# Spread on GpSimd, one engine per image for the statistics, and a new order of turns and stores

## The edit

The spread product moves from VectorE to GpSimd, between the two scalings of the pair before. ScalarE measures the whole first image and nothing of the second; VectorE measures the second in 7 pieces, where it had 6. The turns of ScalarE, TensorE and VectorE are ordered anew: VectorE takes the pieces of pair n+2 in turn n (before, those of n+3), and the group sum on TensorE comes last in its turn. SyncE issues both second stores of pair n-1, then the loads of pair n+4 into the same buffer, then both first stores of pair n; before, the loads stood behind the first stores of pair n.

```diff
--- before.py
+++ after.py
@@ -41,18 +41,15 @@
     PKR = [(0, 28), (28, 56)]
     PKN = len(PKR)
 
-
     PIECE = 448
-    AN = PIECE
-    SPAN = [HW, AN]
-    DPIECES = (HW - AN) // PIECE
-    TUP = 1 + 2 * DPIECES
+    DPIECES = HW // PIECE
+    TUP = 2 * DPIECES
 
     JP = 2
     JN = HW // JP
     WP = W + 2
     TURNS = 4
-    assert CHUNKS == 7 and CHUNK <= 512 and AN + DPIECES * PIECE == HW and JP * JN == HW
+    assert CHUNKS == 7 and CHUNK <= 512 and DPIECES * PIECE == HW and JP * JN == HW
 
     x_v = x.rearrange("n c h w -> n c (h w)")
     out_v = out.rearrange("n c h w -> n c (h w)")
@@ -77,7 +74,7 @@
         pk = [sb(f"pk{i}", [C, H + 2, WP], F32R) for i in range(2)]
         bot = [sb(f"bot{i}", [O, HW], I16) for i in range(2)]
         botf = sb("botf", [O, HW], FP16)
-        junk = [sb(f"junk{i}", [C, SPAN[i]], BF16) for i in range(2)]
+        junk = sb("junk", [C, HW], BF16)
         tuples = [sb(f"tuples{i}", [C, TUP, 3]) for i in range(2)]
         chan = [sb(f"chan{i}", [C, 2, 3]) for i in range(2)]
         spread = sb("spread", [C, 2, CG, 3])
@@ -181,14 +178,13 @@
             for n in range(P + 1):
                 if there(n - 1):
                     store_first(n - 1, 1)
-                if there(n):
-                    store_second(n, 0)
-                    store_first(n, 0)
+                    store_second(n - 1, 1)
                 if n >= 1 and there(n + NB - 1):
                     load(n + NB - 1, 0)
                     load(n + NB - 1, 1)
                 if there(n):
-                    store_second(n, 1)
+                    store_first(n, 0)
+                    store_second(n, 0)
             for b in range(NB):
                 for h in range(2):
                     sp.wait_ge(stored[b][h], 16 * G * ((P - 1 - b) // NB + 1))
@@ -243,9 +239,22 @@
                     pool.tensor_scalar(part, part, xscale[:, h:h + 1], xbias[:, h:h + 1], ALU.mult, ALU.add)\
                         .then_inc(scaled, 1)
 
+            def spread_out(n):
+                if n >= 1:
+                    pool.wait_ge(summed, n)
+                pool.wait_ge(act_square, n + 1)
+                pool.wait_ge(chan_ready, n + 1)
+                pool.tensor_tensor(spread[:, :, :, :], chan[n % 2][:, :, :].unsqueeze(2).to_broadcast([C, 2, CG, 3]),
+                                   place[:, :].unsqueeze(1).unsqueeze(3).to_broadcast([C, 2, CG, 3]), ALU.mult)\
+                    .then_inc(spread_ready, 1)
+
+            pool.wait_ge(place_ready, 1)
+            spread_out(0)
             for n in range(P):
                 parameters(n)
                 scale(n, 0)
+                if there(n + 1):
+                    spread_out(n + 1)
                 scale(n, 1)
 
         @block.scalar
@@ -256,25 +265,21 @@
                     .then_inc(w_signed, 1)
                 act.activation(wraw[:, :], wraw[:, :], ACT.Abs, accum_out=wsum[:, :]).then_inc(w_signed, 1)
 
-            def tuple_of(n, h):
-
-                return chan[n % 2][:, 0, :] if h == 0 else tuples[n % 2][:, 0, :]
-
-            def mean(n, h):
+
+            def mean(n):
                 b = n % NB
                 if n >= 2:
                     act.wait_ge(spread_ready, n - 1)
                 if n >= 1:
-                    act.wait_ge(act_square, 2 * (n - 1) + h + 1)
-                act.wait_ge(x_loaded[b][h], 16 * (n // NB + 1))
-                act.activation(junk[h][:, :], xt[b][:, h, 0:SPAN[h]], ACT.Copy, scale=1.0 / SPAN[h],
-                               accum_out=tuple_of(n, h)[:, 1:2]).then_inc(act_mean, 1)
-
-            def squares(n, h):
-                b = n % NB
-                act.wait_ge(act_mean, 2 * n + h + 1)
-                act.activation(junk[h][:, :], xt[b][:, h, 0:SPAN[h]], ACT.Square, scale=-1.0,
-                               bias=tuple_of(n, h)[:, 1:2], accum_out=tuple_of(n, h)[:, 2:3]).then_inc(act_square, 1)
+                    act.wait_ge(act_square, n)
+                act.wait_ge(x_loaded[b][0], 16 * (n // NB + 1))
+                act.activation(junk[:, :], xt[b][:, 0, :], ACT.Copy, scale=1.0 / HW,
+                               accum_out=chan[n % 2][:, 0, 1:2]).then_inc(act_mean, 1)
+
+            def squares(n):
+                act.wait_ge(act_mean, n + 1)
+                act.activation(junk[:, :], xt[n % NB][:, 0, :], ACT.Square, scale=-1.0,
+                               bias=chan[n % 2][:, 0, 1:2], accum_out=chan[n % 2][:, 0, 2:3]).then_inc(act_square, 1)
 
             def sign(n, h):
                 act.wait_ge(group_ready, 2 * n + h + 1)
@@ -293,23 +298,19 @@
 
             act.wait_ge(const_ready, 1)
             for n in range(-3, P):
+                if there(n):
+                    second(n, 0)
                 if there(n + 2):
-                    mean(n + 2, 1)
-                if there(n + 1):
-                    sign(n + 1, 1)
-                if there(n + 2):
-                    squares(n + 2, 0)
-                    squares(n + 2, 1)
-                if there(n):
-                    second(n, 0)
+                    squares(n + 2)
                 if there(n + 3):
-                    mean(n + 3, 0)
+                    mean(n + 3)
                 if n == -3:
                     weights()
+                if there(n):
+                    second(n, 1)
                 if there(n + 2):
                     sign(n + 2, 0)
-                if there(n):
-                    second(n, 1)
+                    sign(n + 2, 1)
 
         @block.tensor
         def _(pe):
@@ -353,24 +354,22 @@
                 last.then_inc(top_ready, 1)
 
             for n in range(-2, P + 1):
-                if there(n):
-                    sums(n, 2)
+                if n == 0:
+                    pe.wait_ge(w_ready, 1)
+                if there(n):
+                    sums(n, 0)
+                    sums(n, 1)
                 if there(n - 1):
                     take_out(n - 1, 1)
                 if there(n):
+                    sums(n, 2)
                     sums(n, 3)
                     sums(n, 4)
-                if there(n + 2):
-                    sum_group(n + 2)
-                if there(n):
                     sums(n, 5)
                     take_out(n, 0)
                     sums(n, 6)
-                if n == -1:
-                    pe.wait_ge(w_ready, 1)
-                if there(n + 1):
-                    sums(n + 1, 0)
-                    sums(n + 1, 1)
+                if there(n + 2):
+                    sum_group(n + 2)
 
         @block.vector
         def _(dve):
@@ -379,7 +378,6 @@
                 dve.memset(pk[b][:, H + 1:H + 2, :].bitcast(F32), 0.0)
                 dve.memset(pk[b][:, 1:H + 1, 0:1].bitcast(F32), 0.0)
                 dve.memset(pk[b][:, 1:H + 1, WP - 1:WP].bitcast(F32), 0.0)
-                dve.memset(tuples[b][:, 0, 0:1], float(AN))
                 dve.memset(chan[b][:, 0, 0:1], float(HW))
                 last = dve.memset(chan[b][:, 1, 0:1], 1.0)
             last.then_inc(const_ready, 1)
@@ -409,21 +407,14 @@
                 b = n % NB
                 dve.wait_ge(x_loaded[b][1], 16 * (n // NB + 1))
                 for i in range(DPIECES):
-                    last = dve.bn_stats(tuples[n % 2][:, 1 + 2 * i:3 + 2 * i, :].rearrange("c k j -> c (k j)"),
-                                        xt[b][:, 1, AN + i * PIECE:AN + (i + 1) * PIECE])
+                    last = dve.bn_stats(tuples[n % 2][:, 2 * i:2 * i + 2, :].rearrange("c k j -> c (k j)"),
+                                        xt[b][:, 1, i * PIECE:(i + 1) * PIECE])
                 last.then_inc(pieces_done, 1)
 
             def channel_tuples(n):
                 dve.wait_ge(pieces_done, n + 1)
-                dve.wait_ge(act_square, 2 * (n + 1))
                 dve.bn_aggr(chan[n % 2][:, 1, 1:3], tuples[n % 2][:, :, :].rearrange("c k j -> c (k j)"))\
                     .then_inc(chan_ready, 1)
-                if n >= 1:
-                    dve.wait_ge(summed, n)
-                dve.wait_ge(chan_ready, n + 1)
-                dve.tensor_tensor(spread[:, :, :, :], chan[n % 2][:, :, :].unsqueeze(2).to_broadcast([C, 2, CG, 3]),
-                                  place[:, :].unsqueeze(1).unsqueeze(3).to_broadcast([C, 2, CG, 3]), ALU.mult)\
-                    .then_inc(spread_ready, 1)
 
             def group_mean(n):
                 if n >= 2:
@@ -464,27 +455,28 @@
                 dve.scalar_tensor_tensor(out=part, in0=bot[n % 2][:, lo:hi], scalar=oscale[:, 0:1], in1=part,
                                          op0=ALU.mult, op1=ALU.add).then_inc(bot_done, 1)
 
-            for n in range(-3, P + 1):
+            for n in range(-2, P + 1):
                 if there(n - 1):
-                    finish_second(n - 1, 1)
                     for_tensor(n - 1, 1)
-                if there(n + 1):
-                    pack(n + 1, 0)
+                if there(n + 2):
+                    pieces(n + 2)
                 if there(n - 1):
```

(16 more changed lines are left out.)

## The computation

```python
# x: (64, 128, 56, 56) f32; one convolution of 128 to 128 channels, 3x3
def _gn(v, G=32, eps=1e-5):            # group norm without affine, 4 channels a group
    ...
    return ((g - m) / jnp.sqrt(s + eps)).reshape(v.shape)

def _L0_conv_ref(x, weight, gamma, beta, bn_mean, bn_var):
    residual = x
    out = binary_activation(x)         # forward value: sign(x)
    out = binary_conv3x3(out, weight)  # weights: mean |w| of the output channel * sign(w), padding 1
    out = batchnorm_inference(out, gamma, beta, bn_mean, bn_var)
    return out + residual

x = x + _L0_conv_ref(_gn(x), ...)
```

## Where the time went without the edit

| what | value |
|---|---|
| median of 3 runs | 580.87 us (577.33 to 581.28) |
| profiled execution, its own time | 580.37 us |
| its span in the profile | 578.6 us |
| VectorE busy | 531.0 us (92%) |
| ScalarE busy | 498.0 us (86%) |
| TensorE busy | 495.9 us (86%) |
| GpSimd busy | 389.0 us (67%) |
| DMA moved | 206.57 MB, mean 357 GB/s |

### Its profile

One profiled execution on the slowest core, in us unless ns is written; L12 is line 12 of the kernel. 1 busy time (PEld: TensorE's weight loads), 2 busy tenths in 40 slices (PEclk: granted clock), 3 DMA queues, 4 the chain that ended last, 5 costly groups with the idle time before them and its releaser, 6 DMA issues.

```text
span 578.6 us, 6962 instructions
## 1 busy us (share of the span) xinstructions
PE 495.9 (86%) x2313; PEld 402.5 (70%) x2313; DVE 531.0 (92%) x597; ACT 498.0 (86%) x388; POOL 389.0 (67%) x306
## 2 busy tenths in 40 slices
PE   0158999999888989989999899999998998999993
PEld 0057777777777777777777677777777777777772
DVE  2458999999999999999999999999999999999855
ACT  3999999999988899899898999999989989998520
POOL 1377777786676768677676776777777767676800
PEclk9999999999999999999999999999999999999998
DMA  7993499999999999999999999999999999996555
GB/s 280 418 424 156 174 374 383 391 395 370 376 382 363 373 396 382 383 382 389 367 373 395 401 378 387 392 389 380 390 396 409 367 398 389 377 377 259 223 205 240
DMA packets 28404, 206.57 MB, mean 357 GB/s; under 512 B 3665, under 2 KB 3665, under 8 KB 20177
## 3 DMA queue, kind: packets, MB, share of 16 engines
q1 hardware_dynamic: 28368, 206.13, 92.1%
HBM read 103.35 MB, written 102.76 MB: 356 GB/s over the span
## 4 chain that ended last, share of the span: by engine, by line
DVE 55%; DMA 17%; issue 15%; PE 5%; ACT 2%; DVEq 0%; SPq 0%; ACTq 0%
DVE xt L456 14%; DVE xt L464 13%; DVE tuples L412 12%; DVE pk L441 10%; DMA xt<-in_x_dram 9%; DMA out_dram<-xt 8%; PE conv L342 4%; DVE botf L449 4%; DVE chan L419 1%; DVE group L434 1%; ACT junk L276 1%; PE conv L351 1%; DVE spread L424 1%; ACT s L283 0%; SPq L163 0%
## 5 line engine op out<-in xcount | busy, mean ns | idle before, releaser
L342 PE MATMUL conv<-pk,wT 128*128 128x448 f32 x2016 | 469.2, 383 | 39.5 <-DVE xt L456 39.3
L342 PEld LDWEIGHTS conv<-pk,wT 128*128 128x128 f32 x2016 | 375.1, 190 | 105.5 <-issue 61.5
L243 POOL TENSOR_SCALAR xt<-xt,xscale,xbias 128x1568 f32<-128x1568 f32 x128 | 281.4, 2211 | 72.5 <-ACT s L283 72.4
L283 ACT ACTIVATE s<-xt,group 128x3136 bf16<-128x3136 f32 x64 | 185.5, 2898 | 2.3 <-DVE group L434 2.3
L464 DVE SCALAR_TENSOR_TENSOR xt<-bot,oscale,xt 128x1792 f32<-128x1792 int16 x64 | 126.9, 1984 | 2.8 <-ACT bot L291 2.8
L270 ACT ACTIVATE junk<-xt 128x3136 bf16<-128x3136 f32 x64 | 108.2, 1691 | 24.4 <-DMA xt<-in_x_dram 24.4
L291 ACT ACTIVATE bot<-conv 128x1792 int16<-128x1792 f32 x64 | 93.9, 1467 | 36.1 <-PE conv L342 36.0
L456 DVE SCALAR_TENSOR_TENSOR xt<-conv,oscale,xt 128x1792 f32<-128x1792 f32 x64 | 117.8, 1840 | 6.5 <-PE conv L351 6.2
L441 DVE SCALAR_TENSOR_TENSOR pk<-s 128x1568 fp32r<-128x1568 bf16 x64 | 115.3, 1801 | 5.8 <-ACT s L283 5.8
L412 DVE BATCH_NORM_STATS2 tuples<-xt 128x6 f32<-128x448 f32 x192 | 103.8, 606 | 14.5 <-DMA xt<-in_x_dram 14.2
L276 ACT ACTIVATE junk<-xt,chan 128x3136 bf16<-128x3136 f32 x32 | 92.8, 2899 | 0.0
(11 more groups left out here) (42 smaller groups left out, 64.2 us busy)
## 6 DMA issues: line engine op xcount, KB each, us to landing
xt<-in_x_dram SPq DMA_DIRECT2D x64, 1568.0 KB, 12.5
out_dram<-xt SPq DMA_DIRECT2D x64, 896.0 KB, 6.7
out_dram<-xt SPq DMA_DIRECT2D x64, 672.0 KB, 11.1
wraw<-in_L_conv_weight_dram SPq DMA_DIRECT2D x1, 576.0 KB, 12.0
bn<-in_L_conv_gamma_dram SPq DMA_DIRECT2D x1, 0.5 KB, 10.7
bn<-in_L_conv_beta_dram SPq DMA_DIRECT2D x1, 0.5 KB, 10.9
bn<-in_L_conv_bn_mean_dram SPq DMA_DIRECT2D x1, 0.5 KB, 11.0
bn<-in_L_conv_bn_var_dram SPq DMA_DIRECT2D x1, 0.5 KB, 13.0
```

The source lines that it names most:

```text
L243: pool.tensor_scalar(part, part, xscale[:, h:h + 1], xbias[:, h:h + 1], ALU.mult, ALU.add)\
L283: act.activation(s[:, h, :, :].rearrange("c h w -> c (h w)"), xt[n % NB][:, h, :], ACT.Sign, scale=-1.0, bias=group[n % 2][:, h, 0:1]).the ...
L342: last = pe.matmul(conv[:, c, 0:CHUNK], wT[:, t, :], pk[n % 2][:, c * ROWS + ky:(c + 1) * ROWS + ky, kx:kx + W], start=(t == 0), stop=(t = ...
```

## Forecast, written ahead of the run

The prediction took VectorE and the DMA engines as both full at 16.7 us a pair; VectorE's 0.63 us saving, cut to 0.3 by transfers, times 32 pairs gave 10 us, plus at most 1 or 2 at the ends: 571 us, range 560 to 588.

## Measured

Slower: a run takes 4.0% more time than it did.

The changed kernel takes 602.94 us (median of 4 runs, 601.52 to 603.16) against 579.97 us of the kernel before: ratio 1.0397, 95% interval 1.0354 to 1.044. It is slower by 4%, above the range of the prediction.

What follows compares the result with a forecast made beforehand.

Steps and rivals of the forecast that it cites:

- The step that VectorE loses the spread (1.17 us) and gains a piece (0.54 us): VectorE, steady stretch: spread off, one more statistics piece on, 0.63 us less per pair, about 20 us over 32 pairs.
- The step that VectorE finds its inputs ready in the new order: VectorE, new turn order: inputs should be ready, since the other engines have more slack than it; no size given.
- The step that the transfers give part of the gain back: DMA engines: 6.44 MB a pair takes 16.4 us at 393 GB/s, so 0.3 us per pair counted, not 0.63.
- The rival that SyncE's new order leaves the DMA engines idle 0.8 us a pair: SyncE queue: loads block behind stores, DMA idle about 0.8 us per pair, about 595 us; held less likely, slower 0.22.
- The step that the deeper slack makes late loads harmless: Second image's statistics: deeper slack makes late loads harmless but adds no bandwidth; no size given.

## Review

### Why the prediction was wrong

The measured outcome, 602.94 against 579.97 us, has two causes side by side, and both had to be undone to get the time back. First, VectorE's add to the second image (two inputs from SBUF) was moved to where GpSimd scales the next pair, and stands still until that ends: its 4-chunk form went from 2.07 to 3.31 us, and over the run its line from 126.9 to 169.6 us busy. Before, much of that waiting had been GpSimd's, which was not the limit: its scaling fell from 281.4 to 222.8 us busy. Second, SyncE now issues loads right behind the stores that free their buffer and blocks until they land: 249 of 400 us in such waits where it was 59, which took the transfers from 385 to 355 GB/s. With SyncE's order alone put back the kernel took 596.6 us, with the order of the two adds alone put back 603.5 us, with both 583.0 us (ratio 1.006 to the kernel before). So 20 of the 23 us lie in these two, and neither is worth much while the other stands.

Point by point:

- The step that VectorE loses the spread (1.17 us) and gains a piece (0.54 us), so that its work shrinks by 0.63 us a pair. The two terms were right: over 32 pairs the spread's line lost 36.4 us and the pieces gained 17.0. What failed in it is the silent part, that all other instructions keep their lengths in a new order. The add to the second image gained 1.41 us a pair in the steady stretch (125.0 us / 23 = 5.43 against 96.6 us / 24 = 4.03), twice what was saved. The trace of before had the sign of it: the 3-chunk form of that add took 1.95 us, the same add to the first image 1.61, and the spread, 24 elements, took 1.17 us where GpSimd's scaling still ran:

```profile
L424 DVE TENSOR_TENSOR spread<-chan,place x32: 183/1179/1317, 20.6 to 530.7; 128x24 f32<-128x24 f32 x32
```

  Its shortest length was 0.18 us. So some 1.0 us of the 1.17 that the sum took off VectorE was no work but a wait for GpSimd, and such a wait falls on whichever instruction comes to stand there.
- The step that VectorE finds its inputs ready in the new order. Right until the transfers fell behind, and of no use: it was busy 150.0 of 150 us in the first steady stretch. It did not wait for inputs, it waited for GpSimd within an instruction, where the profile counts it as busy.
- The step that the transfers give part of the gain back, so that 0.3 us a pair, 10 us in all, remain. That the transfers are a limit of their own was right, and it is shown: with SyncE's order put back and GpSimd's scaling cut to a sliver, VectorE had 22 us of slack in 400 and the transfers still ran at a share of 1.00 and 390 GB/s. The size was off. I took 393 GB/s from one window of 17 us; windows of 400 us show 385 before and 390 at best, a difference of 0.2 us a pair. Even that kernel, with most of the scaling left out, was only 0.8% faster than the one before, about 5 us.
- The rival that SyncE's new order leaves the DMA engines idle 0.8 us a pair, 595 us, held for less likely since the first image's load is let go while the second's store still moves. It came true, and larger, as one of the two causes: share 0.94 and 353 GB/s, or 18.2 us a pair against 16.7. The reason given against it was true and worth little. In one turn of the trace the two last stores took 13.8 and 13.2 us to land, the first load went out at 315.46 us and the second at 317.10, so that the head start was 1.6 us. The first load came 11.6 us after the last store, in a slice where the share had sunk to 0.55, and the next pair's finished stores stood behind them: an add that ended at 309.93 was stored at 317.48.
- The step that the deeper slack makes late loads harmless. It hid the slow transfers for a while only. From 100 to 400 us VectorE waited for nothing, at 17.3 us a pair; from 400 to 520 us it was idle 7.45 us (2.1 for images, 5.4 for sums of ScalarE, which itself waited 24.0 us for images), at 18.3 us a pair, since the transfers, slower than it, had used up the pairs loaded ahead.

Not tried: the spread alone put back on VectorE, and a SyncE order that serves the new turns best. The remaining 0.6% between the kernel with both things put back and the kernel before lies at the end of the run, as far as one profile of each shows it: in the steady stretch its pairs take 16.68 us against 16.74, but from the channel statistics of the last pair to the end it takes 54.6 us against 48.3, and VectorE waits 10.3 us there for TensorE, against 6.2. Its cast to FP16 grew too, 0.81 us in the mean against 0.53, since it now meets the scaling, without making the steady pace longer.

### What to carry to other kernels

Before moving an instruction with two SBUF inputs, or a cast, look up what GpSimd does at its new place: a wait there shows as a longer busy time, not as idle time, so compare the mean of each form with its shortest length. In an issue queue that works in order, a wait for a store to land holds up all that stands behind it; leave other work between a store and the load that reuses its buffer. Where two limits lie within a few per cent of each other, undoing one change at a time can acquit both, so undo them together once.

### What the runs showed of the hardware

- VectorE's add with two inputs in SBUF waits for the end of the GpSimd instruction that runs, and then takes the time of its columns: in the changed kernel the add began at 309.86, GpSimd was done at 311.32, and the add was over at 313.19 us, where 2.07 us is its undisturbed length. Adds with one input in PSUM (2.07 us before and after) and the statistics pieces (0.61 us before and after) were not lengthened. The Trainium skill, "SBUF — State Buffer", section "Who interferes with whom", says of VectorE's 2-port modes that whoever issues first blocks the other for the whole instruction; these traces show the same of an add with two SBUF inputs.
- It works both ways. GpSimd's power of two elements took 2.41 us in the kernel before, started at 301.99 us beside an add to the second image that ended at 303.85, and 0.71 us after the change, where it runs beside the statistics pieces.
- GpSimd's scaling costs a fixed part for each instruction: 1.65 us for 1568 columns (half of 3.30), 0.667 us for 392, 0.35 us for 28. With each image scaled in eight instructions it also lost its place to VectorE at some of the seams: 1.05 us in the mean where 0.667 was undisturbed. One piece that began at 311.97 us, while VectorE packed signs (two SBUF inputs), took 4.27 us and ended only after a cast and a second pack, which was over at 315.87. So the instruction that waited was not the next in turn there.
